# A two-layer graph kernel on eight cores: two-tile phases up to tile 12, and chunk 0 of the matrix read in two halves

**Trace summary.** How to read it: one execution, slowest core, us unless ns; L and a number is a source line. 1 busy time by engine, 2 the same in 40 slices (tenths; PEclk the granted TensorE clock), 3 DMA queues, 4 the chain that set the end, 5 groups by cost and what they waited for, 6 DMA issues and landing times.

```text
span 567.1 us, 6778 instructions; the slowest of 8 cores (558.9 to 567.1 us)
## 1 busy us (share of the span) xinstructions
PE 514.9 (91%) x2378; PEld 428.4 (76%) x2378; DVE 436.2 (77%) x585; ACT 312.2 (55%) x425; POOL 257.8 (45%) x197
## 2 busy tenths in 40 slices
PE   3739888999899999999999999999899999989794
PEld 3737666788688888888888888887688877867683
DVE  2764458777897898689888658479989898898845
ACT  2107667466672692573683475155866395857611
POOL 0200767697979697449353410045330725417001
PEclk9758999899999999999999999999899999999897
DMA  8997998999598988498677946983164372320001
GB/s 217 353 308 202 321 306 282 299 290 314 160 325 293 223 292 251 137 328 262 207 238 196 357 151 230 322 282 136 52 222 159 99 254 81 143 74 2 1 1 38
DMA packets 31107, 119.15 MB, mean 210 GB/s; under 512 B 4064, under 2 KB 5088, under 8 KB 27488
## 3 DMA queue, kind: packets, MB, share of 16 engines
q1 hardware_dynamic: 31072, 118.71, 65.8%
HBM read 118.17 MB, written 0.52 MB: 209 GB/s over the span
## 4 chain that ended last, share of the span: by engine, by line
PE 47%; issue 16%; POOLq 13%; DVE 8%; POOL 8%; DMA 4%; ACT 2%; SPq 1%; DVEq 1%; ACTq 0%
PE bank_l L569 21%; PE bank_a L569 19%; POOLq L1167 7%; DMA raw<-in_blocks 4%; POOLq L1165 4%; POOL deg_left L1180 4%; PE bank_e L646 3%; DVE part_lo L725 2%; PE bank_e L569 2%; DVE agg L844 2%; DVE agg L739 1%; DVE sta_lo L770 1%; POOL rstd L1194 1%; SPq L477 1%; POOL raw L1150 1%
## 5 line engine op out<-in xcount | busy, mean ns | idle before, releaser
L725 DVE TENSOR_TENSOR part_lo<-raw,part_hi 128x1024 fp32r<-128x1024 f32 (+1 forms) x110 | 185.5, 1705 | 48.7 <-ACT part_hi L1032 48.3
L1032 ACT ACTIVATE part_hi<-raw 128x1024 fp32r<-128x1024 f32 (+1 forms) x110 | 135.0, 1243 | 91.3 <-POOL raw L1150 35.9
L1163 POOL TENSOR_TENSOR deg_left<-deg_left,raw 128x512 f32<-128x512 f32 x88 | 148.9, 1692 | 41.4 <-DMA raw<-in_blocks 29.7
L569 PE MATMUL bank_l<-part_hi,sta_hi 128*128 128x512 f32 x288 | 116.6, 405 | 14.1 <-DVE part_lo L725 11.6
L569 PE MATMUL bank_l<-part_lo,sta_hi 128*128 128x512 f32 x288 | 114.3, 398 | 0.0
L569 PE MATMUL bank_l<-part_hi,sta_lo 128*128 128x512 f32 x288 | 114.0, 397 | 0.0
L569 PE MATMUL bank_a<-part_hi,sta_hi 128*128 128x512 f32 x272 | 107.1, 394 | 6.2 <-DVE part_lo L725 6.1
L569 PE MATMUL bank_a<-part_hi,sta_lo 128*128 128x512 f32 x272 | 106.0, 390 | 0.0
L569 PE MATMUL bank_a<-part_lo,sta_hi 128*128 128x512 f32 x272 | 105.9, 389 | 0.0
L1180 POOL TENSOR_TENSOR deg_left<-deg_left,nodes 128x256 f32<-128x256 f32 x32 | 34.1, 1095 | 105.0 <-ACT deg_left L1059 105.0
L569 PEld LDWEIGHTS bank_l<-part_hi,sta_hi 128*128 128x128 f32 x288 | 55.5, 193 | 28.5 <-DVE part_lo L725 8.9
(11 more groups left out here) (145 smaller groups left out, 674.3 us busy)
## 6 DMA issues: line engine op xcount, KB each, us to landing
raw<-in_blocks SPq DMA_DIRECT2D x90, 512.0 KB, 8.7
pieces<-in_rows SPq DMA_DIRECT2D x52, 512.0 KB, 10.1
raw<-in_blocks SPq DMA_DIRECT2D x16, 1024.0 KB, 7.9
raw<-in_own SPq DMA_DIRECT2D x8, 1024.0 KB, 5.4
nodes<-in_xt SPq DMA_DIRECT2D x6, 512.0 KB, 9.1
nodes<-in_blocks SPq DMA_DIRECT2D x6, 512.0 KB, 15.6
pieces<-in_rows SPq DMA_DIRECT2D x12, 256.0 KB, 10.0
stay<-in_blocks SPq DMA_DIRECT2D x4, 512.0 KB, 18.5
```

What stands on the lines that cost most here:

```text
L569: ins = pe.matmul(banks[h][:], sta[:, s, h * P:(h + 1) * P], mov[:, cols], start=first and n == 0, stop=last and n == len(order) - 1)
L725: dve.tensor_tensor(part(part_lo, u), source(u), part(part_hi, u).bitcast(F32), ALU.subtract).then_inc(lo_ready, 1)
L1032: act.activation(part(part_hi, u), source(u), ACT.Copy).then_inc(hi_ready, 1)
L1163: ins = pool.tensor_tensor(to, p, q, ALU.add)
```

**Old kernel.**

- median of the runs: 569.7 us
- lowest run: 569.49 us
- profiled execution: 568.91 us, span of its slowest core 567.1 us
- spans of the 8 cores: 558.9 to 567.1 us
- busy: PE / DVE / ACT / POOL: 514.9 / 436.2 / 312.2 / 257.8 us
- moved by DMA: 119.15 MB, mean 210 GB/s
- low parts on VectorE (L725), 128x1024: 110, 1705 ns each
- additions into `agg` (L739), 128x512: 94 in two groups, 682 and 683 ns each
- column sums on GpSimd (L1163): 88, 1692 ns each

**Task.**

```python
def reference(x, adj, W0, W_sa, a_sa, W_gcnb, b_gcnb, Wa, ba, Wb, bb):   # x 4096x256, adj 4096x4096
    deg = jnp.sum(adj, axis=1)                       # layer 0, over all rows
    dinv = (deg + 1.0) ** (-0.5)
    aug = dinv[:, None] * (adj + jnp.eye(n)) * dinv[None, :]
    x = layernorm(x + relu(aug @ x @ W0))
    # layer 1
    attn_a = sigmoid(concat([adj @ x, x]) @ Wa.T + ba)
    attn_b = sigmoid(concat([adj @ x, x]) @ Wb.T + bb)
    h = x @ W_sa
    scores = (h @ a_left)[:, None] + (h @ a_right)[None, :]
    e = jnp.where(adj != 0, jnp.exp(-leaky_relu(scores, 0.01)), 0.0)
    x_a = (e / (e.sum(1, keepdims=True) + 1e-05)) @ h
    x_b = adj @ (x @ W_gcnb) + b_gcnb
    return layernorm(x + sigmoid(attn_a * x_a + attn_b * x_b))
```

**Modification.** The first three phases, of four tiles each, become six of two tiles. Chunk 0 is laid out apart and read by halves of 256 of its nodes (4 MB each): the first half of everything goes first, the second half is loaded between the first units. VectorE alone adds the blocks of each half up (TensorE's part in those sums goes away), and two one-column matmuls give the degrees of two tiles. Only two tiles' degrees are needed before phase 0, and the second half gives those of phase 1, so neither phase has row pieces. Fewer x tiles are loaded and multiplied with W0 ahead. ScalarE, not VectorE, copies the sums of the first phase to `agg`. TensorE sums one chunk's columns in each of the first five phases.

```diff
--- before.py
+++ after.py
...
-PHASES = [(0, 4), (4, 8), (8, 12), (12, 16), (16, 20), (20, 24), (24, 32)]
+PHASES = [(t, t + 2) for t in range(0, 12, 2)] + [(12, 16), (16, 20), (20, 24), (24, 32)]
...
-    return k < ROW_SUMMED and i == k + 1
+    return ROW_CHUNK.get(k) == i
...
-    if k == 0:
+    if k < 2:
         return []
...
-XT_LOADS = [(0, 4, -1), (4, 8, -1), (8, 12, 1), (12, 16, 2), (16, 20, 3), (20, 24, 4), (24, 32, 5)]
-XT_AT = {0: 0, 1: 6, 2: 2, 3: 2, 4: 2, 5: 6}
-SETUP = 4
-ROW_SUMMED = 2
+XT_LOADS = [(0, 4, -1), (4, 8, 0), (8, 12, 2), (12, 16, 3), (16, 20, 5), (20, 24, 6), (24, 32, 8)]
+XT_AT = {0: 5, 2: 5, 3: 5, 5: 2, 6: 2, 8: 6}
+SETUP = 7
+ROW_CHUNK = {0: 1, 1: 1, 2: 1, 3: 2, 4: 2}
+SECOND_ROWS = (2, 4)
...
-AHEADS = [3, 3, 3, 5, 5, 5]
-STA_HIGH = {3: (1, 1), 5: (3, 2)}
-STA_LOW = {3: (1, 1, 1, 1), 5: (3, 2, 1, 1)}
+AHEADS = [2, 3, 3, 3, 3, 3, 5, 5, 5]
+LEFT_AT = [3] + [a + 2 for a in AHEADS[1:]]
+STA_HIGH = {2: (1, 1), 3: (1, 1), 5: (3, 2)}
+STA_LOW = {2: (1, 1, 1, 1), 3: (1, 1, 1, 1), 5: (3, 2, 1, 1)}
...
+HALF = CHUNK // 2
+
+START_GROUPS = [(24, 26), (28, 30), (0,), (2,), (4, 6), (8, 10), (12, 14), (16, 18), (20, 22)]
+SECOND_LOADS = [2, 0, 1, 3, 4, 5, 6, 7, 8]
+SECOND_SUMS_AT = [0, 0, 0, 1, 1, 2, 3, 4, 5]
...
+        def pairs_at(pairs, h):
+
+
+            tile, count = pairs[0], len(pairs)
+            if tile >= 24:
+                return pieces[:, 2 * h + (tile - 24) // 4, :].rearrange("p (q n) -> p q n", q=count)
+            if tile == 0:
+                at = raw[:, 0:2 * CHUNK]
+            elif tile == 2:
+                at = stay[:, 4:8, :].rearrange("p s d -> p (s d)")
+            elif tile < 16:
+                at = nodes[:, 2 * tile:2 * tile + 4 * count, :].rearrange("p s d -> p (s d)")
+            else:
+                s = 8 + 2 * (tile - 16) + (STA // 2 if tile >= 20 else 0)
+                at = stay[:, s:s + 4 * count, :].rearrange("p s d -> p (s d)")
+            return at.rearrange("p (q h n) -> p q h n", q=count, h=2)[:, :, h, :] if h is not None else at
         def source(u):
-            if u.kind in "LS" and u.stays:
-                return stays_at(u.tiles[0])
+            if u.kind == "L" and u.halves:
+                return pairs_at(u.tiles[0:1], None).rearrange("p (h t n) -> p t h n", h=2, t=2)
             if u.kind == "Y":
                 return nodes[:, u.tiles[0]:u.tiles[1], :].rearrange("p t d -> p (t d)")
             return ex[:, u.c % 2, :] if u.kind == "E" else raw_block(u)
         def part(t, u):
             return t[:, u.part_place * 2 * CHUNK:u.part_place * 2 * CHUNK + u.width]
...
+            def load_half(h, g):
+                at, pairs = FIRST_AT[h, g], START_GROUPS[g]
+                src = first[at:at + P * len(pairs) * CHUNK].rearrange("(p q n) -> p q n", p=P, q=len(pairs))
+                sp.dma_start(pairs_at(pairs, h), src).then_inc(half_in[h][g], 16)
...
-            for s in START_SUMS:
-                load_start(s)
+            for g in range(len(START_GROUPS)):
+                load_half(0, g)
+            load_half(1, SECOND_LOADS[0])
...
+                    if k == 0:
+                        for g in SECOND_LOADS[1:]:
+                            if min(SECOND_SUMS_AT[g] + 1, 5) == step.n - START[0]:
+                                load_half(1, g)
...
             def left_degrees(k):
                 a, b = PHASES[k]
+                if k < 2:
+                    pe.wait_ge(half_summed[k], 3)
+                    for t in range(a, b):
+                        ins = pe.matmul(bank_t[0][:, t - a:t - a + 1], start_sum[:, (t - a) * P:(t - a + 1) * P], ones[:, 0:1],
+                                        start=True, stop=True)
+                    ins.then_inc(left_done, 1)
+                    return
                 done = max([u.sums for u in UNITS if u.summed and u.i in chunks_of(k) and u.k < k], default=None)
...
             for u in UNITS[:START[0]]:
                 y_batch(u)
-            pe.wait_ge(deg_zero, 1)
-            for s in START_SUMS:
-                if not s.by_dve:
-                    start_degrees(s)
-            start_degrees_of_dve()
+            pe.wait_ge(ones_ready, 1)
+            left_degrees(0)
...
                         dve.wait_ge(sums_ready, u.result + 1)
                     else:
                         dve.wait_ge(unit_used, u.n + 1)
-                    if u.k == 0:
-                        dve.tensor_copy(agg[:, u.i, h, :], banks[h][:]).then_inc(kept[h], 1)
-                    else:
-                        dve.tensor_tensor(agg[:, u.i, h, :], banks[h][:], agg[:, u.i, h, :], ALU.add).then_inc(kept[h], 1)
+                    dve.tensor_tensor(agg[:, u.i, h, :], banks[h][:], agg[:, u.i, h, :], ALU.add).then_inc(kept[h], 1)
...
+            def half_sum(h, g):
+
+
+                if g == 0:
                     return
-                dve.drain()
-                if s.n < len(START_SUMS) - 2:
-                    dve.tensor_tensor(start_sum, source(first) if s.done == 2 else start_sum, source(s), ALU.add).then_inc(dve_summed, 1 + (s.done == 2))
-                    return
-                one, two = source(s)[:, 0:CHUNK], source(s)[:, CHUNK:]
-                if s.n == len(START_SUMS) - 2:
-                    dve.tensor_tensor(start_rest, one, two, ALU.add).then_inc(dve_summed, 1)
-                else:
-                    dve.tensor_tensor(start_rest, start_rest, one, ALU.add)
+                pairs = START_GROUPS[g]
+                dve.wait_ge(half_in[h][g], 16)
+                if g == 1:
+                    dve.wait_ge(half_in[h][0], 16)
+                if 2 * h in pairs:
+                    dve.wait_ge(diagonal_done, h + 1)
+                if g > 1:
                     dve.drain()
-                    dve.tensor_tensor(start_rest, start_rest, two, ALU.add).then_inc(dve_summed, 1)
+                q = slice(pairs == (2,), 1 if pairs == (0,) else 2)
+                to = start_sum.rearrange("p (q n) -> p q n", q=2)[:, q, :]
+                ins = dve.tensor_tensor(to, pairs_at(START_GROUPS[0], h) if g == 1 else to, pairs_at(pairs, h), ALU.add)
+                if g <= 2:
+                    ins.then_inc(half_summed[h], 1)
+                if g == len(START_GROUPS) - 1:
+                    dve.drain()
+                    dve.tensor_tensor(start_sum[:, 0:CHUNK], start_sum[:, 0:CHUNK], start_sum[:, CHUNK:], ALU.add)
+                    dve.drain()
+                    dve.tensor_tensor(start_sum[:, 0:HALF], start_sum[:, 0:HALF], start_sum[:, HALF:CHUNK], ALU.add).then_inc(half_summed[h], 1)
             def keep_early(u):
...
+            for g in range(len(START_GROUPS)):
+                half_sum(0, g)
+                if g in (3, 4):
+                    keep_early(UNITS[g - 3])
+            degrees(0)
...
+                    if k == 0:
+                        for g in range(len(START_GROUPS)):
+                            if SECOND_SUMS_AT[g] == u.n - START[0]:
+                                half_sum(1, g)
...
+            def keep_first(u):
+                for h in range(2):
+                    if h == 0:
+                        act.wait_ge(sums_ready, u.result + 1)
+                    else:
+                        act.wait_ge(unit_used, u.n + 1)
+                    act.activation(agg[:, u.i, h, :], banks_of(u)[h][:], ACT.Copy).then_inc(kept[h], 1)
             for k in range(LAST):
...
+                        old = UNITS[step.n - 2]
+                        if old.kind == "L" and old.k == 0:
+                            keep_first(old)
...
-                raw_loaded(pool, u)
+
+                if u.halves:
+                    pool.wait_ge(half_in[u.k][group_of(u.tiles[0])], 16)
+                else:
+                    raw_loaded(pool, u)
```

More of the change, by code:

```diff
@@ L114, with group_of @@
 LAST_BANKS = "lale" + "l" * (CHUNKS - 4)
[L117 to L132, removed]
+HALF = CHUNK // 2
+START_GROUPS = [(24, 26), (28, 30), (0,), (2,), (4, 6), (8, 10), (12, 14), (16, 18), (20, 22)]
+SECOND_LOADS = [2, 0, 1, 3, 4, 5, 6, 7, 8]
+SECOND_SUMS_AT = [0, 0, 0, 1, 1, 2, 3, 4, 5]
+def group_of(tile):
+    return next(n for n, g in enumerate(START_GROUPS) if tile in g)
+FIRST_AT, _at = {}, 0
+for _h in range(2):
+    for _g, _pairs in enumerate(START_GROUPS):
+        FIRST_AT[_h, _g] = _at
+        _at += P * len(_pairs) * CHUNK
+FIRST_SIZE = _at
 class Unit:
@@ L147, in __init__ @@
         self.row_summed = kind == "L" and row_summed(k, i)
-        self.stays = kind == "L" and i == 0 and RT <= self.tiles[0] < 24
+        self.halves = kind == "L" and i == 0 and self.tiles[0] < 24
+        self.stays = self.halves and self.tiles[0] > 0
 def plan():
@@ L190, in plan @@
             mine = slice(u.place, u.place + places)
[L191 to L194, removed]
+            u.before = [old for old in holders[mine] if old]
             holders[mine] = [u] * places
-            loads[u.place] += 1
+            loads[u.place] += not u.halves
             u.load = loads[u.place]
```

(30 more changed lines are left out.)

124 lines of the change are left out of this document (55 added, 69 removed).

**Effect.** Change in run time: +0.36%.

The changed kernel takes 571.2 us (median; the kernel before, run beside it, 568.5 us). The ratio is 1.0036, 95% interval 1.0023 to 1.0049. The prediction had 558 us, range 548 to 569.

What follows compares the result with a forecast made beforehand. Bound first by chunk 0's read and VectorE's additions, then by VectorE in phases 1 to 5. Phase 0 from 27 to 52 us, then 135 us, reaches 187; 569.7 - 12 gives about 558 us, range 548 to 569.

Steps and rivals of the forecast that it cites:

- near 27 us: Start of phase 0: about 13 us less reading and 4 us shorter column sums let it begin 17 us earlier.
- takes some 25 us: Phase 0: about 8 MB to read at 0.31 MB/us, so it ends near 52 us.
- Phases 1 to 5 become VectorE-bound: Phases 1 to 5: 32 more evictions, 20 us, on VectorE; a unit costs it 3.0 us against 2.4 of PE work.
- The 27 us per phase: Each of phases 1 to 5: 8 x 3.0 us plus about 3 us for stationaries, degrees and Y; 135 us together.
- Three more boundaries, each exposing a microsecond or so: Added phase boundaries before tile 12: the degree chain exposes about a microsecond at each; the stretch ends near 187 us.
- the strongest way to the other side: Two-tile phases: VectorE and GpSimd slow each other, units take 3.4 us, boundaries expose 4 us; lead eaten, near 572 us.
- Before, tile 12 began near 198 us: Kernel before the change: the start of tile 12, against which the changed kernel's 187 us was set.
- The sum: Start to tile 12: phase 0 ends near 52 us, phases 1 to 5 take 135, the stretch ends near 187.
- the lead of 11 us: At tile 12: the changed kernel near 187 us, the kernel before near 198; a lead of about 11 to 12 us.
- The last step: From tile 12 to the end: PE works without gaps, so the lead of about 11 to 12 us reaches the end.

**Why the prediction was wrong.**

**What became of the change.** It let TensorE begin 13.9 us earlier (29.2 us for 43.1). It then took 174.6 us from there to tile 12, where the kernel before took 161.4. At tile 12 0.7 us of the lead was left, and from tile 16 on nothing. The 13.2 us split by the two traces so:

| phase 0 to tile 12, us | before | changed | more |
|---|---|---|---|
| TensorE waits for operands or issue | 10.6 | 5.9 | -4.7 |
| TensorE waits for VectorE's eviction | 0 | 9.6 | +9.6 |
| lost to the lower clock (length of each phase times what its granted clock lacks) | 4.3 | 8.1 | +3.8 |
| the rest: TensorE's work, and gaps too short for the list | 146.5 | 151.0 | +4.5 |
| sum | 161.4 | 174.6 | +13.2 |

The third row is an upper bound, as part of the low clock may fall into waits that are counted above. In the fourth, TensorE has 24 more matmuls of 256 columns (72 for 48, 0.12 us apart, 2.9 us): the x W0 of four tiles that used to be done before phase 0.

**The main cause** is that TensorE stalls in the short phases, above all for evictions: 9.6 us up to tile 12, and none in the kernel before. A two-tile phase has one unit (12 matmuls, 2.7 us) to a chunk, a four-tile phase two. At the end of a phase VectorE makes the low stationaries of the next phase ahead of the eviction that the last unit waits for, and in a two-tile phase that is too long. All four eviction waits stand there, ahead of the last unit of phases 1, 2, 4 and 5. Phases 4 and 5 took 57.5 us for the four tiles that took 49.1 before; 4.6 us of that were such waits. Two changes to the kernel show it:

- With four-tile phases put back from tile 4 on, and GpSimd's sums at full width, tiles 4 to 11 took 101.4 us in place of 113.9, and the eviction waits in them fell from 7.4 us to none. (Its phase 1, still of two tiles, had 9.3 us of them.)
- With GpSimd's column sums cut to 64 columns, four low stationaries took 1.67 us instead of 3.70, `dinv` no longer stood behind a long sum, the eviction waits fell from 9.6 to 0.3 us, tile 12 began 12.6 us earlier, and the kernel took 558.6 us (ratio to the kernel before 0.9822).

The second relief does more than take these waits away. The kernel before gained as much from it (559.8 us, ratio 0.9818), as its waits for late operands went from 10.6 us to 3.3. Between the two kernels it closes only 3.3 of the 13.2 us: 9.9 are still lost, 1.0 in tiles 0 to 3, 5.1 in tiles 4 to 7 and 3.8 in tiles 8 to 11. So the evictions are the largest single wait as the kernel stands, not the whole loss; with them gone, late low parts, a lower clock behind them and the extra work of the short phases keep most of the lead. An eviction put ahead of the low stationaries was not tried.

**The slowest core.** The eight cores of the changed kernel's trace lie 13.4 us apart (8.2 before), and the slowest one counts. The quickest waited 3.9 us for evictions and began tile 12 at 191.2 us, the slowest 9.6 and 203.8. Over the runs the spans of the eight cores average 563.0 us (563.6 before) and that of the slowest core 569.2 (566.8 before): the loss of 2.7 us between the medians is one of the slowest core. Why the cores differ is open.

**Phase 0 earlier, "near 27 us".** Right in kind, off by 2 us: 29.2 us, a lead of 13.9 us, not 17.

**Phase 0 "takes some 25 us".** It took 32.3, and this was as dear as the step that failed in kind below. TensorE waited 4.8 us in it, 4.0 for low parts, and had a granted clock of 0.90, where a two-tile phase without waits took 25.1 us. Nothing that was cut shortened it much: narrow GpSimd sums left it at 31.3 us, shorter row reads besides at 31.7, and the least of all runs was 30.7. VectorE is busy for 29.4 of its 32.3 us, as it must add up the second half of chunk 0 there. The prediction counted only the bytes. Whether the second half's reading or its additions set that length was not separated.

**"Phases 1 to 5 become VectorE-bound", by the evictions.** This was the step that failed in kind. With VectorE's additions cut from 512 to 32 columns, some 40 us of them gone, tile 12 began at 205.7 us (203.8 with them), and the kernel still took 567.5 us (ratio 0.9983). The 27 us per phase came near by accident: they took 28.4, 31.3, 25.1, 26.0 and 31.5 us. TensorE's work for such a phase is 25 us, where the prediction had 8 x 2.4 = 19; a unit's 12 matmuls start 0.23 us apart and take 2.7 us. TensorE is thus full in a good phase, and the bad ones lose time to waits and to the lower clock behind them.

**"Three more boundaries, each exposing a microsecond or so".** Four waits cost 9.6 us, the longest 4.0, and a lower clock followed. The prediction's sum left these three boundaries out, too: 52 us and 135 make 187 without them. Its sentence on the strongest way to the other side named the mechanism, VectorE and GpSimd slowing each other and about 4 us of the chain exposed at a boundary, and deserved to be the main case. That its 572 us lie beside the measured 571.2 is partly luck: it had 3.4 us for every unit, where the phases of 25.1 and 26.0 us took 3.1 and 3.3, and it shared the two figures of phase 0 and of tile 12 that were off.

**"Before, tile 12 began near 198 us".** That was read from the low stationaries of the next phase, which are made ahead of it. TensorE's first matmul of tile 12 came at 204.5 us.

**The sum.** The changed kernel reached tile 12 at 203.8 us, not 187. Of these 16.8 us, 2.2 came with the start, 7.3 with phase 0 and 7.3 with phases 1 to 5 (142.3 us for 135). The kernel before was 6.5 us later than the prediction had it, so of the lead of 11 us 0.7 was left. The last step, that from tile 12 on the lead stays as it is, held in the traces within about a microsecond: 362.6 us to the end before, 362.7 after.

**What else was ruled out.** With 128-column row reads alone the kernel took 568.8 us, 2 us of gain. With four-tile phases put back from tile 4 on it took 576.8, in spite of the gain behind tile 4: phase 1 then lasted 49.4 us, with 7 MB of rows wanted in it and DMA busy at 0.96. With GpSimd's sums taken over a constant, so that no load waited for GpSimd, it took 571.7. With GpSimd's sums and row reads both cut, the kernel before took 555.0 us and the changed one 555.7. There TensorE of the kernel before, once begun, waited 1.2 us in all (147.5 us to tile 12), 24.6 us on average for every two tiles; the changed one took 31.7 us in phase 0, 24.8 in each of phases 1 to 4 and 28.9 in phase 5, with DMA busy at 0.99. So 7 us went in phase 0 and 4 in phase 5, and of a lead of 13.3 us 0.9 was left. Cutting the rows read in phase 5 as well brought nothing (557.0 us), as the stall at its end came back.

**What stays open.** The 2.7 us between the medians are not in the two traces, as the changed kernel's trace is of its quickest run; the spans of all runs put them down to the slowest core, but not to a cause. With narrow GpSimd sums the changed kernel is 5.3 us ahead at tile 12 in the traces, yet the ratios are level, 0.9822 and 0.9818. These two traces are of its quickest run (557.5 us) and of the slowest of the kernel before with that cut (560.7), and 2.3 us of the 5.3 are gone at tile 16. The other order of eviction and low stationaries is untried, and what makes phase 0 long was not parted.

**What to carry to other kernels.**

An earlier start is worth only what the engines that work beside the one that starts can keep up with; before counting on it, ask of every later stretch what holds TensorE there, and see where each phase begins in both traces. When phases or chunks are made smaller, look at the order of work inside each in-order queue: a job that was hidden behind two units of work is bare behind one. When the slowest core is the metric, look at all cores: here the mean one stood still while the slowest fell back. And a relief that helps the old kernel as much as the new one, as the cut of GpSimd's sums did here, is no explanation of the difference between them.

**What the runs showed of the hardware.**

VectorE's low part of 128x1024 takes 1.21 us by itself and up to 2.3 us while GpSimd adds 128x512 tiles; a low stationary takes 0.48 us or 1.5. The additions into `agg`, which read a PSUM bank and one SBUF tile, took 655 to 695 ns in all the runs, GpSimd busy or not. The low stationaries of the changed kernel and of the one with narrow GpSimd sums, from phase 1 to tile 12 (ns min/median/max, first and last start):

```profile
L770 DVE SCALAR_TENSOR_TENSOR sta_lo<-nodes,dinv,sta_hi x12: 476/1492/1520, 83.0 to 197.1; 128x256 fp32r<-128x256 f32 x12
```

```profile
L770 DVE SCALAR_TENSOR_TENSOR sta_lo<-nodes,dinv,sta_hi x12: 477/511/551, 79.9 to 187.2; 128x256 fp32r<-128x256 f32 x12
```

The short operation is hit threefold, as both are longer by about one microsecond at most: 2.3 - 1.2 = 1.1 us and 1.5 - 0.5 = 1.0 us. The Trainium skill, page "SBUF — State Buffer", section "SBUF: two separate sides", says that a VectorE operation with two SBUF inputs and a GpSimd operation that reads SBUF take an exclusive port pair, each for its whole instruction, while the other is blocked. The trace agrees: these 1.0 us are nearly one GpSimd addition (1.27 us at the least), and the additions into `agg`, with one SBUF input, are not lengthened.

The contention also moves work instead of removing it. With the additions into `agg` narrow, the mean low part rose from 1362 to 1819 ns; that VectorE then met GpSimd more often is the likely reason.
